# Heads of the second attention in 32-row blocks, scores computed in both orientations, probabilities no longer turned

## What was changed

The twelve heads lie in three blocks of 128 rows, each head in 32 rows of which 16 hold data. GpSimd spreads the query and key weights to that layout ahead of the stage, and the projection weights come by twelve transfers. All queries and keys are projected once. Scores are computed twice: with queries as rows, from which VectorE takes the negated maximum, and with keys as rows. The maxima are turned and added to the queries in row 16 of each head, where the keys hold a one, so that the turned scores come out with the maximum subtracted, and ScalarE's exponential writes the probabilities with keys as rows. The values carry a column of ones, so that row 16 of each head's output is its row sum; one product with `selb` spreads the sums over the head's rows, and VectorE divides. Neither probabilities nor outputs are turned, the spreading of queries and the `stay_busy` calls inside the stage are gone, and the loops are unrolled. The lines that this replaces are those of the listing above from the first key projection to the output projection; only added lines are shown, and buffer layouts are cut.

```diff
...
+        by_head = mask12[:, 0:HC * H].rearrange("p (c h) -> p c h", c=HC)
...
+        KT1, QT1 = (flat(L)[:, n * HC * B * NT:(n + 1) * HC * B * NT].rearrange("p (c n) -> p c n", c=HC) for n in range(2))
+        v32 = flat(OT0)[:, 1160:1160 + 4 * HP]
+        v32h = v32.rearrange("p (m h e) -> p m h e", m=4, h=H)
...
+        PT1 = v0f[:, 0:1024].rearrange("p (g h k n) -> p g h k n", g=2, h=2, k=2)
+        nmx1 = v0f[:, 1024:1792].rearrange("p (g n) -> p g n", g=2)
+        nmx1h = v0f[:, 1024:1792].rearrange("p (g h e) -> p g h e", g=2, h=H)
...
+
+        def tile1(t):
+            a_ = (t // 2) * NT + (t % 2) * P
+            return slice(a_, a_ + P)
+
+        def head_rows(hd):
+            return slice(32 * (hd % 4), 32 * (hd % 4) + 32)
...
+                if p == MP // 2:
+                    sp.wait_ge(s_cleared, 11)
+                    for hd in range(H):
+                        lo = hd * HD1 % KP
+                        sp.dma_start(wpp[32 * (hd % 4):32 * (hd % 4) + HD1, hd // 4, :],
+                                     a["wp1"][lo:lo + HD1, hd * HD1 // KP, :]).then_inc(s_aw, 16)
...
+            nc.gpsimd.memset(wpq, 0.0).then_inc(s_cleared, 1)
+            nc.gpsimd.memset(wpk, 0.0).then_inc(s_cleared, 1)
+            nc.gpsimd.memset(wpp, 0.0).then_inc(s_cleared, 1)
+            nc.gpsimd.memset(vcbuf[0:H, :], 0.0).then_inc(s_cleared, 1)
+            pool.wait_ge(s_cleared, 12)
+            pool.wait_ge(s_aw, 16)
+            for n, w in enumerate((wpq, wpk)):
+                for k in range(KD):
+                    nc.gpsimd.tensor_copy(w[:, k, :].rearrange("p (h e) -> p h e", h=H)[:, :, 0:HD1],
+                                          wq1[:, k, n * D:(n + 1) * D].rearrange("p (h e) -> p h e", h=H)).then_inc(s_cleared, 1)
             for n in range(NB):
                 pool.wait_ge(s_yst[n], 16 * len(range(n, MP, NB)))
             for t in range(TILES):
                 for k in range(TOPK):
                     nc.gpsimd.indirect_dma_start(yg[0:rows(t), t, k, :], None, ys,
                                                  bass.IndirectOffsetOnAxis(posi[0:rows(t), k, t:t + 1], 0)).then_inc(s_gath[t], 16)
+            nc.gpsimd.memset(v32, 0.0).then_inc(s_cleared, 1)
+            nc.gpsimd.memset(v0f[:, 1024:1792], 0.0).then_inc(s_cleared, 1)
+            pool.wait_ge(s_cleared, 18)
+            nc.gpsimd.memset(v32h[:, :, :, HD1], 1.0).then_inc(s_cleared, 1)
...
+            pe.wait_ge(s_cleared, 16)
             pe.wait_ge(s_xt, 3 * TILES)
...
+
+            def heads1(w, c, at):
                 for b in range(B):
                     for k in range(KD):
...
+                        i = mm(bank[:, at + b, 0:NT], w[:, k, c * P:(c + 1) * P], xT[:, k, b * NT:(b + 1) * NT], k == 0, k == KD - 1)
+                i.then_inc(s1_pre, 1)
+
+            def values1(v, at):
+                m = P if v < 4 else H
                 for k in range(KD):
...
+                    i = mm(bank[0:m, at, 0:D], xT[:, k, cols(v)] if v < 4 else xc1[:, k, v - 4, :],
                            wq1[:, k, 2 * D:3 * D], k == 0, k == KD - 1)
...
+                i.then_inc(s1_pre, 1)
+
+            def scores1(u):
+                t, g = divmod(u, GR)
+                if u:
+                    pe.wait_ge(s1_mx, u)
+                for hd in (2 * g, 2 * g + 1):
+                    r, b = head_rows(hd), t // 2
+                    i = mm(bank[:, hd % 2, 0:NT], QT1[r, hd // 4, tile1(t)], KT1[r, hd // 4, b * NT:(b + 1) * NT])
+                i.then_inc(s1_dps, 1)
+
+            def turn_max1(t):
+                pe.wait_ge(s1_mx, GR * (t + 1))
+                for c in range(HC):
+                    i = nc.tensor.transpose(bank[:, 6 + t % 2, c * P:(c + 1) * P], nmx1[:, t % 2, c * P:(c + 1) * P], ident)
+                i.then_inc(s1_nps, 1)
+
+            def scores1T(u):
+                t, g = divmod(u, GR)
+                if u >= 2:
+                    pe.wait_ge(s1_exp, u - 1)
+                for k in range(2):
+                    for hd in (2 * g, 2 * g + 1):
+                        r = head_rows(hd)
+                        key = (t // 2) * NT + k * P
+                        i = mm(bank[:, 2 + 2 * (u % 2) + hd % 2, k * P:(k + 1) * P], KT1[r, hd // 4, key:key + P], QT1[r, hd // 4, tile1(t)])
+                if g == 0:
+                    for c in range(HC):
+                        i = mm(bank[0:H, 2, 2 * P:3 * P], KcB[:, t // 2, c, :], QT1[:, c, tile1(t)], c == 0, c == HC - 1)
+                i.then_inc(s1_sps, 1)
+
+            def attend1(u):
+                t, g = divmod(u, GR)
+                pe.wait_ge(s1_exp, u + 1)
+                for k in range(2):
+                    for hd in (2 * g, 2 * g + 1):
+                        of = (2 * (t // 2) + k) * HP + hd * 32
+                        i = mm(bank[head_rows(hd), 6 + t % 2, (hd // 4) * P:(hd // 4 + 1) * P], v32[:, of:of + 32],
+                               PT1[:, u % 2, hd % 2, k, :], g < 2 and k == 0, False, skip_group_check=True)
+                i.then_inc(s1_ops, 1)
+
+            def attend_class1(t):
+                for c in range(HC):
+                    i = mm(bank[:, 6 + t % 2, c * P:(c + 1) * P], VcB[:, t // 2, c * P:(c + 1) * P], pcT1[:, t % 2, :],
+                           False, True, skip_group_check=True)
+                i.then_inc(s1_ops, 1)
+
+            def row_sums1(t):
+                pe.wait_ge(s1_os, t + 1)
+                mm(bank[:, 6 + t % 2, 0:HP], selb, Osb).then_inc(s1_rps, 1)
+
+            heads1(wpk, 0, 4)
+            heads1(wpq, 0, 6)
+            heads1(wpk, 1, 2)
+            pe.wait_ge(s1_kev, 1)
+            pe.wait_ge(s1_qev, 1)
+            scores1(0)
+            heads1(wpq, 1, 4)
+            heads1(wpk, 2, 6)
+            scores1(1)
+            pe.wait_ge(s1_kev, 2)
+            heads1(wpq, 2, 2)
+            pe.wait_ge(s1_qev, 2)
+            scores1(2)
+            pe.wait_ge(s1_kev, 3)
+            values1(0, 6)
+            values1(1, 7)
+            scores1(3)
+            values1(2, 4)
+            values1(3, 5)
+            pe.wait_ge(s1_qev, 3)
+            scores1(4)
+            pe.wait_ge(s1_xc, 1)
+            pe.wait_ge(s1_vev, 1)
+            values1(4, 6)
+            scores1(5)
+            pe.wait_ge(s1_vev, 2)
+            values1(5, 7)
+            pe.wait_ge(s1_vcb, 1)
+            turn_max1(0)
+            pe.wait_ge(s1_vcb, 2)
             pe.wait_ge(s1_qm, 1)
...
             for b in range(B):
...
+                for c in range(HC):
+                    i = mm(bank[0:NR, 7, 0:NT], QcB[:, c, b, :], KT1[:, c, b * NT:(b + 1) * NT],
+                           b == 0 and c == 0, b == 1 and c == HC - 1)
+            i.then_inc(s1_pre, 1)
+            pe.wait_ge(s1_vev, 4)
+            pe.wait_ge(s_cleared, 19)
+            for u in range(4 * GR):
+                t, g = divmod(u, GR)
+                if g == 0:
+                    if t:
+                        attend1(u - 1)
+                        attend_class1(t - 1)
+                    pe.wait_ge(s1_qa, t + 1)
+                scores1T(u)
+                if u + GR < 4 * GR:
+                    scores1(u + GR)
+                if g:
+                    attend1(u - 1)
+                if g == 2 and t:
+                    row_sums1(t - 1)
+                if g == GR - 1 and t < 3:
+                    if t == 0:
+                        pe.wait_ge(s1_cl, 2)
+                    else:
+                        pe.wait_ge(s1_ot, t)
+                    turn_max1(t + 1)
+            attend1(4 * GR - 1)
+            attend_class1(3)
+            pe.wait_ge(s1_cl, 4)
             for k in range(2):
...
+                nc.tensor.transpose(bank[:, 4, k * NR:(k + 1) * NR], PC1[:, k * P:(k + 1) * P], ident[0:NR, 0:NR])
+            nc.tensor.transpose(bank[0:H, 4, 2 * NR:3 * NR], PCc, ident[0:NR, 0:NR]).then_inc(s1_ctps, 1)
+            row_sums1(3)
+
+            def project1(t):
+                for c in range(HC):
+                    i = mm(bank[0:rows(t), t, 0:D], QT1[:, c, cols(t)], wpp[:, c, :], c == 0, c == HC - 1)
                 i.then_inc(s1_prps, 1)
+
+            pe.wait_ge(s_aw, 16 + 16 * H)
+            pe.wait_ge(s1_ot, 3)
+            for t in range(3):
+                project1(t)
+            pe.wait_ge(s1_ct, 1)
+            for b in range(B):
+                for c in range(HC):
+                    o = bank[:, 5, (b * HC + c) * H:(b * HC + c + 1) * H]
+                    for k in range(2):
+                        of = (2 * b + k) * HP + c * P
+                        mm(o, v32[:, of:of + P], PCT[:, k, b * H:(b + 1) * H], k == 0, False)
+                    i = mm(o, VcB[:, b, c * P:(c + 1) * P], PCTc[:, b * H:(b + 1) * H], False, True)
+            i.then_inc(s1_ocps, 1)
+            pe.wait_ge(s1_ot, 4)
+            project1(3)
+            pe.wait_ge(s1_otc, 1)
+            project1(4)
 
...
+            for c in range(HC):
+                at = (6, 4, 2)[c]
```

(195 more changed lines are left out.)

99 lines of the change are left out of this document (8 added, 91 removed).

## The computation

```python
def _L1_attn_ref(x, w_qkv, w_proj, b_proj):      # x: 2 x 257 x 192
    H, D = (12, 16)
    SCALE = D ** (-0.5)
    qkv = jnp.einsum('bnc,ec->bne', x, w_qkv)
    qkv = qkv.reshape(B, N, 3, H, D).transpose(2, 0, 3, 1, 4)
    q, k, v = (qkv[0], qkv[1], qkv[2])
    attn = jnp.einsum('bhqd,bhkd->bhqk', q, k) * SCALE
    attn = jax.nn.softmax(attn, axis=-1)
    out = jnp.einsum('bhqk,bhkd->bhqd', attn, v)
    out = out.transpose(0, 2, 1, 3).reshape(B, N, C)
    return jnp.einsum('bnc,oc->bno', out, w_proj) + b_proj
...
h = h + _L1_attn_ref(_layernorm(h, axis=-1), L1_attn_w_qkv, L1_attn_w_proj, L1_attn_b_proj)
h = h + _L1_ffn_ref(_layernorm(h, axis=-1), L1_ffn_slots, ...)
```

## Baseline

| what | value |
| --- | --- |
| time, median of 3 runs | 722.07 us (718.2 to 723.04) |
| time of the profiled execution | 718.24 us |
| its span | 716.5 us |
| TensorE busy | 524.5 us (73%) |
| VectorE busy | 332.9 us (46%) |
| ScalarE busy | 219.5 us (31%) |
| mean granted clock of TensorE | 0.831 |
| HBM read | 120.29 MB |

### One profiled run, no edit

One profiled execution on the slowest core, in us unless ns is written; L12 is line 12 of the kernel. 1 busy time (PEld: TensorE's weight loads), 2 busy tenths in 40 slices (PEclk: granted clock), 3 DMA queues, 4 the chain that ended last, 5 costly groups with the idle time before them and its releaser, 6 DMA issues.

```text
span 716.5 us, 10761 instructions
## 1 busy us (share of the span) xinstructions
PE 524.5 (73%) x3739; PEld 333.7 (47%) x3739; DVE 332.9 (46%) x1152; ACT 219.5 (31%) x776; POOL 127.0 (18%) x159
## 2 busy tenths in 40 slices
PE   1969886766526938998889688989896446577674
PEld 1646643544525624555555267878462111243342
DVE  5279798999985171333332537565443000110001
ACT  0355357566824310344435113333220000000000
POOL 0051655376670024000000500000000000000000
PEclk9977886756755876999999889999788686888889
DMA  8500000001000009999991194000004999999995
GB/s 189 160 1 1 0 1 0 2 0 36 0 0 1 4 7 340 341 393 400 402 396 35 44 358 202 0 0 1 0 1 181 423 425 422 415 408 412 412 412 204
DMA packets 39427, 125.95 MB, mean 176 GB/s; under 512 B 5228, under 2 KB 17928, under 8 KB 35288
## 3 DMA queue, kind: packets, MB, share of 16 engines
q1 hardware_dynamic: 38488, 123.59, 44.9%
q0 software_dynamic: 896, 1.84, 0.8%
HBM read 120.29 MB, written 5.12 MB: 175 GB/s over the span
## 4 chain that ended last, share of the span: by engine, by line
PE 41%; DVE 22%; DMA 21%; ACT 5%; issue 5%; SPq 4%; POOL 2%; DVEq 0%; ACTq 0%; POOLq 0%
PE bank L615 38%; DMA arena<-in_fc 16%; DMA OT<-expert_rows 4%; DVE arena L1478 3%; DVE arena L1506 2%; SPq L525 2%; ACT arena L1147 2%; DVE arena L1510 2%; PE bank L982 2%; POOL expert_rows L602 1%; DVE arena L1558 1%; DVE L L1765 1%; DMA expert_rows<-L,posi 1%; DVE arena L1497 1%; ACT arena L1101 1%
## 5 line engine op out<-in xcount | busy, mean ns | idle before, releaser
L615 PE MATMUL bank<-arena,OT 128*64 128x192 f32 (+1 forms) x640 | 78.3, 399 | 4.7 <-DVE OT L1703 4.3
L615 PE MATMUL bank<-arena,v 128*32 128x384 f32 x384 | 44.2, 627 | 35.0 <-DMA arena<-in_fc 35.0
L615 PE MATMUL bank<-cstb 128*128 128x512 bf16 (+1 forms) x247 | 66.6, 427 | 1.5 <-DVE h L1696 1.5
L615 PE MATMUL bank<-arena,L 128*32 128x192 f32 x768 | 43.4, 387 | 27.8 <-DMA arena<-in_fc 26.7
L615 PEld LDWEIGHTS bank<-arena,OT 128*64 128x64 f32 x640 | 44.4, 138 | 35.8 <-issue 24.0
L1286 ACT ACTIVATE OT<-bank,v 128x64 f32<-128x64 f32 x192 | 41.1, 346 | 55.2 <-PE bank L879 55.1
L615 PE MATMUL bank<-arena,qf 64*128 64x257 f32 (+1 forms) x144 | 40.1, 560 | 17.4 <-ACT qf L1101 9.6
L615 PEld LDWEIGHTS bank<-arena,L 128*32 128x32 f32 x768 | 27.1, 128 | 43.7 <-DMA arena<-in_fc 32.3
L615 PE MATMUL bank<-PT,v 128*64 128x128 f32 (+1 forms) x192 | 23.2, 384 | 29.6 <-ACT PT L1101 29.6
L615 PEld LDWEIGHTS bank<-arena,v 128*32 128x32 f32 x384 | 14.5, 137 | 64.6 <-DMA arena<-in_fc 39.2
L1913 DVE SCALAR_TENSOR_TENSOR L<-bank,v,L 128x192 f32<-128x192 f32 x16 | 6.7, 418 | 79.2 <-PE bank L615 79.2
(11 more groups left out here) (337 smaller groups left out, 980.9 us busy)
## 6 DMA issues: line engine op xcount, KB each, us to landing
arena<-in_fc SPq DMA_DIRECT2D x32, 1152.0 KB, 11.8
arena<-in_fc SPq DMA_DIRECT2D x64, 576.0 KB, 12.0
arena<-in_w2e SPq DMA_DIRECT2D x31, 576.0 KB, 6.7
arena<-in_w1e SPq DMA_DIRECT2D x31, 384.0 KB, 5.4
arena<-in_w1e SPq DMA_DIRECT2D x31, 192.0 KB, 6.0
expert_rows<-hb SPq DMA_DIRECT2D x1, 2048.0 KB, 11.8
OT<-expert_rows SPq DMA_DIRECT2D x16, 128.0 KB, 7.7
expert_out<-neg SPq DMA_DIRECT2D x16, 96.0 KB, 6.4
```

What stands on the lines that cost most here:

```text
L615: return nc.tensor.matmul(o, l, r, start=start, stop=stop, **kw)
```

## Expected

TensorE was taken to bound the second attention, with any saving there reaching the end whole. Start 24, loop 41 and ending 11 gave 76 against 92 us, 16 saved: 706 us, range 692 to 719.

## Measured

Slower: a run takes 2.9% more time than it did.

The changed kernel takes 742.55 us as the median of 4 runs (741.01 to 744.54), the kernel before 721.85 us (718.2 to 723.04). The ratio is 1.0291, with a 95% interval of 1.026 to 1.0323. The profiled execution of after took 744.54 us, its span is 742.6 us (before 716.5), and the mean granted clock fell from 0.831 to 0.795.

What follows compares the result with a forecast made beforehand.

Steps and rivals of the forecast that it cites:

- 24 us (start): Second attention before its loop: key, query and value projections, first six score pairs, class scores and waits, 24 us against 20.7.
- 41 us (loop): Second attention, twenty-four head pairs and tiles: turned scores, scores for the maxima and outputs, taken as 41 us.
- 11 us (ending): End of the second attention, up to the class outputs: about 11 us, as before (11.8).
- The rival named in the prediction: Second attention: nothing overlaps (loop 62 us), clock 0.86, so loop 72, kernel 737 us; slower by over 1% had chance 0.08.
- the overlap that the prediction halved as a guess: Attention loop: outputs alternating between column blocks cost about half, loop 50 us; with 32-row products overlapping too, 31; taken 41.
- VectorE "stays below" TensorE: Second attention's loop: VectorE, at 0.70 us per maximum, stays below the 41 us taken for the loop.

## Review

### Why the prediction was wrong

The kernel was predicted at 706 us, 16 us faster than before, by a sum for the second attention, up to the class outputs, of 24 us (start), 41 us (loop) and 11 us (ending) against 92. It takes 742.55 us against 721.85. Up to the class outputs the stage takes 27.4 + 70 + 11.3 = 108.7 us; with the last projections it takes 112.7 us against 95.3.

**The main cause is the clock of TensorE.** The new loop runs 27 us at a granted clock of 1.00 and the last 43 at 0.50, and a unit of one head pair and tile costs 1.64 us at the one and 3.01 us at the other. With two full 128-row bf16 products put into each unit, and all else kept, the clock stayed at 1.00 and the loop took 60.1 us instead of 70, although about 8.6 us of work were added; the kernel took 729.4 us. With the row sums copied instead of inverted, and the projection weights fetched later, the clock held by itself, the loop took 50.1 us and the stage 89.5 us. The 23 us between that and 112.7 us are more than the whole loss of the kernel against before (20.7). Little of it is the reciprocals' own waits, which went too: with the reciprocals in place and the clock held by busy products, the loop less these products takes 60.1 - 8.6 = 51.5 us, close to 50.1.

**What makes it fall.** In the changed kernel a reciprocal of 128x384 takes VectorE 2.55 us between two maxima, TensorE stands idle for 1.6 us, and the clock is 0.50 two microseconds later. With the reciprocal replaced by a copy ten of eleven executions took 716 to 724 us, with it in place all four took 741 us or more. With the reciprocal cut into three blocks the gap only moved to the start of the next tile (1.72 us), the clock fell right there, and the kernel took 741.7 us. But a gap of that length is not the only way: with eight full products put into it, the clock fell 4 us behind them and after a wait of 0.89 us, and with the sums copied it fell once behind a wait of 0.77 us. Behind other waits of 0.77 and 0.89 us it held. So idle time seems to make the fall likelier, but no run isolates it, and a length that is safe wasn't found: what starts the fall stays open.

**What keeps it down.** At 0.50 TensorE was busy for 36.16 of 36.20 us, nearly all with products of 32 rows or 32 columns, and the clock didn't rise. In the run with the gap filled it rose within 3 us of the start of eight full 128x128 bf16 products, and in the changed kernel some 4 us into the full-size float32 products of the ending. The Trainium skill, "TensorE: Matmul & The Clock Gate", section "What's actually happening", says that the throttled state is the default and that activity releases it, by how busy the engine has been. The fall after idle time agrees. The 36 us of nearly unbroken work that didn't release it do not, and there the measurement decides.

**The rival named in the prediction had the right cause, and its size by luck.** It said that with the busy work gone the clock might be 0.86 and nothing would overlap, loop 72 us, kernel 737 us. The loop took 70 us. But that is two errors that cancel: the products do overlap (below), and the clock was 0.50 for 43 us, 0.69 on average over the loop. The step that failed was to give the likeliest case the full clock, when the change took out both the busy products and most 128-row products that filled the old loop.

**The unit was priced well, the loop was not.** The forecast loop of 41 us is 1.7 us a unit, and at full clock a unit takes 1.64 us. Left out were the 2.9 us at each change of tile and what lies around the units: the loop at full clock takes 50.1 us. The old loop has such an excess too (59.6 us against 24 units of 2.15 us, 51.6), so a bare sum of units was set against a measured stage. Of the overlap that the prediction halved as a guess, most came: eight output instructions pass in about 0.56 us and eight of the turned scores in 0.64 us, where 0.96 was the price without overlap, and four scores for the maxima in 0.44 us where 0.88 was.

**VectorE "stays below" TensorE: true of its sum, false of its order.** It was judged by 0.70 us per maximum. The reciprocal, the one new costly operation (2.55 us), wasn't priced at all; at 384 columns it costs more than three maxima, and it stands ahead of a maximum that TensorE waits for.

**The start** was to take 24 us and took 27.4; it began at a clock of 0.50 for 6.5 us (the old start did too, for about 3 us), which costs about half of that, 3.3 us. **The ending** was to take 11 us up to the class outputs and took 11.3, though its first 4 us ran at 0.50 and the last reciprocal of 2.56 us stands there; the last projections add 4 us.

**Outside the stage nothing was forecast, and 6.5 us were lost.** The projection weights now come as twelve transfers instead of one, issued in 6.56 us in the middle of the expert weights, which are the limit of that stage. With these moved behind the last expert weights the experts took 128.6 us (before 128.2, after 134.7) and the kernel 734.7 us. In four other traces with the transfers in the middle the experts took 130.4 to 133.1 us, so 6.5 us is the upper end of this cost. The prediction took the stage alone for the place of the change.

**Given back later:** from the addition of the class tokens to the end of the kernel the changed one is 1.0 us shorter. Before, TensorE idled at a clock of 0.53 ahead of the next layer norm, its forty busy instructions took 11.4 us at 0.77, and the turning of the normalised tokens waited for them; after, that stretch has 1.00, and nothing waits. From that addition to that turning 11.5 us pass instead of 13.2. All profiled variants of the changed kernel share the shorter rest (206.2 to 206.6 us). This was read from the traces and not tested alone.

Even with the clock held and the transfers moved, the restructured stage takes 89.5 us against 95.3: some 6 us, not 16, are what the new arithmetic saves, and that without the division.

### What to carry to other kernels

When a change replaces full products with narrow ones, price the loop at both levels of the clock, and look for the longest idle stretch that the new order makes: a shorter instruction count is worth nothing if the rest of the loop runs at half speed. Busy products look like waste in a profile; here two per unit were worth 13 us. Price every new operation on the helper engines by itself and ask which wait it stands in front of, and count the issue time of small transfers in a queue that feeds a stage bound by DMA.

### What the runs showed of the hardware

- The clock can be in either state for the same stream of mostly 32-row and 32-column products: held at 1.00 for 50.1 us, or kept at 0.50 for 36 us with hardly any idle time. Even executions of one program differed in this (ten at 716 to 724 us, one at 745).
- A VectorE reciprocal of 128x384 float32 from PSUM takes 2.55 us; an addition of the same size (0.56 us) or a maximum over 514 columns (0.69 us) takes less than a third of it.
- Issuing twelve transfers of 12 KB from SyncE in a row took 6.56 us, about 0.55 us each; nothing else was issued from that queue meanwhile.
